# Eighteen convolution taps as fp32 products with diagonals, 64-row projection products, ternary weights by rounding, and a new order of all engines

## The diff under test

Three things are computed in another way, and the lists of calls of all four engines are in a new order.

Convolution: five blocks (256, 256, 512, 512 and 512 pixels) instead of four pairs. `PE_TAPS` says how many of the last taps of a block TensorE makes, as products of a 128 x 128 diagonal of the tap's weights with the shifted image: none, nine, three, three, three. ScalarE makes the nine diagonals. VectorE's first tap of a block adds the sum from PSUM; block 1 is copied by ScalarE. The convolution's bias no longer goes into the accumulator but, through the projection, into the projection's bias.

```diff
+PE_TAPS = (0, 9, 3, 3, 3)
+                def conv_bias():
...
+                    mm(psK[1][:, 0:D], bias_cols[:], proj[:, 0, :], start=True, stop=False, skip_group_check=True)
+                    mm(psK[1][:, 0:D], two_rows[:], brow[0:1, :], start=False, stop=True, skip_group_check=True).then_inc(S["conv_bias_done"], 1)
+
+                def convolve(b, k):
...
+                    ins = mm(psM[1][:, 0:rows * W].rearrange("p (r w) -> p r w", w=W), diag[:, k, :],
+                             xpad[:, first + dy:first + dy + rows, dx:dx + W], start=(k == 9 - PE_TAPS[b]), stop=(k == 8), skip_group_check=True)
...
+                def diagonal(k):
...
+                    fn(diag[:, k, :], ident[:], ACT.Copy, scale=cols[:, TAPS + k:TAPS + k + 1]).then_inc(S["diag_done"], 1)
+
+                def take_conv(b):
...
+                    fn(conv[:, max(b - 1, 0) % 2, at:at + rows * W], psM[1][:, 0:rows * W], ACT.Copy).then_inc(S["conv_copied"], 1)
...
                     if k == 0:
...
-                        ts(acc, win, cols[:, TAPS:TAPS + 1], cols[:, CONVB:CONVB + 1], ALU.mult, ALU.add).then_inc(S["conv_step"], 1)
...
+                            stt(acc, win, cols[:, TAPS:TAPS + 1], part, ALU.mult, ALU.add).then_inc(S["conv_step"], 1)
+                        else:
+                            ts(acc, win, cols[:, TAPS:TAPS + 1], None, ALU.mult).then_inc(S["conv_step"], 1)
```

```diff
-                        mm(psP[j][:, u * D:(u + 1) * D], conv[:, a // 2 % 2, token:token + P], proj[:, j, :], start=(u == 0), stop=False,
-                           skip_group_check=True)
+                        for j, part in enumerate(halves):
+                            mm(psP[j][:, u * D:(u + 1) * D], conv[part, a // 2 % 2, token:token + P], proj[part, j, :], start=(u == 0), stop=False,
+                               skip_group_check=True)
...
-                            ins = mm(psM[h][:, 0:D], ka[:, a % KR, t, h * P:(h + 1) * P], xa[:, a % XR, t, :],
-                                     start=(a == 0 and n == 0 and t == 0), stop=(a == GA - 1 and n == 2 and t == T - 1), skip_group_check=True)
+                            ins = mm(psM[0][:, h * D:(h + 1) * D], ka[:, a % KR, t, h * P:(h + 1) * P], xa[:, a % XR, t, :],
+                                     start=(a == 0 and n == 0 and t == 0 and h == 0), stop=(a == GA - 1 and n == 2 and t == T - 1), skip_group_check=True)
```

```diff
-                    ts(over16, (w1n, w2n)[i], tern[:, i, 1:2], 0.5, ALU.mult, ALU.is_gt).then_inc(S["compared"], 1)
-                    ts(under16, (w1n, w2n)[i], tern[:, i, 1:2], -0.5, ALU.mult, ALU.is_lt).then_inc(S["compared"], 1)
-                    tt((w1T, w2T)[i][:].rearrange("p a b -> p (a b)"), over16, under16, ALU.subtract).then_inc(S["w16_done"], 1)
+                    ts(w, w, tern[:, i, 1:2], ROUND, ALU.mult, ALU.add).then_inc(S["rounded"], 1)
+                    ts(w, w, ROUND - 1.0, ROUND + 1.0, ALU.max, ALU.min).then_inc(S["clamped"], 1)
+                    fn((w1T, w2T)[i][:].rearrange("p a b -> p (a b)"), (w1n, w2n)[i], ACT.Identity, bias=round_col[:]).then_inc(S["w16_done"], 1)
```

Order: some 300 calls of the lists stand elsewhere. On GpSimd, for one:

```diff
                 low_x(6)
+                low_x(7)
                 normalise(4, 0)
                 normalise(4, 1)
-                low_x(7)
-                power_rms()
...
                 add_q(0, 1)
+                power_rms()
                 weigh_h(0)
```

More of the change, by code:

```diff
@@ L29 @@
 NH = 16
+HALF = 64
 T = 4
@@ L188, in vit_block, with block_rows, vector_taps, vector_done @@
         XCH = (10, 18, 26, 34)
+        def block_rows(b):
+            return (b * GR, GR) if b < 2 else (2 * GR * (b - 1), 2 * GR)
+        def vector_taps(b):
+            return 0 if PE_TAPS[b] == 9 else 9 - PE_TAPS[b]
+        def vector_done(b, k):
+            return sum(vector_taps(i) for i in range(b)) + k + 1
+        def conv_ready(eng, b):
+            if PE_TAPS[b] == 9:
+                eng.wait_ge(S["conv_copied"], sum(PE_TAPS[i] == 9 for i in range(b + 1)))
+            else:
+                eng.wait_ge(S["conv_step"], vector_done(b, vector_taps(b) - 1))
         def last_load(pair):
@@ L246, in _, with project @@
                 mm, tr = nc.tensor.matmul, nc.tensor.transpose
-                def project(a, j):
+                def conv_bias():
+                    pe.wait_ge(S["proj_in"], 16)
+                    pe.wait_ge(S["rows_in"], 32)
+                    pe.wait_ge(S["consts"], 1)
+                    pe.wait_ge(S["bias_cols_done"], 1)
+                    mm(psK[1][:, 0:D], bias_cols[:], proj[:, 0, :], start=True, stop=False, skip_group_check=True)
+                    mm(psK[1][:, 0:D], two_rows[:], brow[0:1, :], start=False, stop=True, skip_group_check=True).then_inc(S["conv_bias_done"], 1)
+                def convolve(b, k):
+                    first, rows = block_rows(b)
+                    dy, dx = divmod(k, 3)
+                    if k == 9 - PE_TAPS[b]:
+                        pe.wait_ge(S[f"x_in{last_load(max(b - 1, 0))}"], 16)
+                        used = [i for i in range(b) if PE_TAPS[i]]
+                        if used and PE_TAPS[used[-1]] == 9:
+                            pe.wait_ge(S["conv_copied"], sum(PE_TAPS[i] == 9 for i in used))
+                        elif used:
+                            pe.wait_ge(S["conv_step"], vector_done(used[-1], 0))
+                    pe.wait_ge(S["diag_done"], k - 9 + max(PE_TAPS) + 1)
+                    ins = mm(psM[1][:, 0:rows * W].rearrange("p (r w) -> p r w", w=W), diag[:, k, :],
+                             xpad[:, first + dy:first + dy + rows, dx:dx + W], start=(k == 9 - PE_TAPS[b]), stop=(k == 8), skip_group_check=True)
+                    if k == 8:
+                        ins.then_inc(S["taps_done"], 1)
+                def project(a):
                     if a == 0:
@@ L469, in token_sums @@
                         ins.then_inc(S["st_done"], 1)
[L471 to L478, removed]
+                convolve(1, 0)
+                conv_bias()
+                convolve(1, 1)
+                convolve(1, 2)
+                project(0)
+                convolve(1, 3)
+                convolve(1, 4)
@@ L479, in _ @@
+                convolve(1, 5)
+                convolve(1, 6)
+                convolve(1, 7)
+                convolve(1, 8)
+                convolve(2, 6)
+                convolve(2, 7)
+                convolve(2, 8)
+                project(1)
+                convolve(3, 6)
+                convolve(3, 7)
+                convolve(3, 8)
+                project(2)
+                convolve(4, 6)
                 transpose_x(0, 0)
                 transpose_x(0, 1)
+                project(3)
@@ L681, in _, with bias_columns @@
                 fn = nc.scalar.activation
+                def bias_columns():
+                    act.wait_ge(S["cols_in"], 16)
+                    act.wait_ge(S["consts"], 1)
+                    for part in range(0, P, 32):
+                        ins = fn(bias_cols[:, part:part + 1], cols[:, CONVB:CONVB + 1], ACT.Copy)
+                    ins.then_inc(S["bias_cols_done"], 1)
+                def diagonal(k):
+                    act.wait_ge(S["cols_in"], 16)
+                    act.wait_ge(S["consts"], 1)
+                    fn(diag[:, k, :], ident[:], ACT.Copy, scale=cols[:, TAPS + k:TAPS + k + 1]).then_inc(S["diag_done"], 1)
+                def take_conv(b):
+                    first, rows = block_rows(b)
+                    at = first % (2 * GR) * W
+                    act.wait_ge(S["taps_done"], sum(PE_TAPS[i] > 0 for i in range(b + 1)))
+                    if b > 2:
+                        for j in range(2):
+                            act.wait_ge(S[f"proj{j}_done"], 2 * (b - 3) + 2)
+                    fn(conv[:, max(b - 1, 0) % 2, at:at + rows * W], psM[1][:, 0:rows * W], ACT.Copy).then_inc(S["conv_copied"], 1)
                 def gelu_y(a, j):
-                    act.wait_ge(S["proj_done"], 2 * a + j + 1)
+                    act.wait_ge(S[f"proj{j}_done"], a + 1)
                     need(act, S["z_done"], 2 * (a - 2) + j + 1)
@@ L725, in add_magnitudes, with ternary @@
                     fn(junk, w, ACT.Abs, accum_out=absum[:, i:i + 1]).then_inc(S["abs_done"], 1)
+                def ternary(i):
+                    act.wait_ge(S["clamped"], i + 1)
+                    fn((w1T, w2T)[i][:].rearrange("p a b -> p (a b)"), (w1n, w2n)[i], ACT.Identity, bias=round_col[:]).then_inc(S["w16_done"], 1)
                 def take_mT():
@@ L792, in _ @@
                 load_constants()
+                diagonal(0)
+                diagonal(1)
+                bias_columns()
+                diagonal(2)
+                diagonal(3)
+                diagonal(4)
+                diagonal(5)
+                diagonal(6)
+                diagonal(7)
+                diagonal(8)
                 gelu_y(0, 0)
@@ L903, in _ @@
                 take_qT(0, 1)
+                ternary(0)
+                ternary(1)
                 take_yT(0, 0)
@@ L949, in _ @@
```

(141 more changed lines are left out.)

656 lines of the change are left out of this document (292 added, 364 removed).

## The computation

```python
# x: (4, 64, 64, 64); D = 256, 16 heads of 16, hidden 1024
y = depthwise_conv3x3(x, conv_w, 'SAME') + conv_b           # 9 taps per channel
y = gelu(y @ proj_w.T + proj_b)                             # 64 -> 256
h = y * rsqrt(mean(y * y) + 1e-4) * norm_w

n = layernorm(h)                                            # attention, linear in the tokens
q, k, v = heads(n @ Wq + bq), heads(n @ Wk + bk), heads(n @ Wv + bv)
q, k = softmax(q, axis=-1), softmax(k, axis=-1)
context = einsum('bhnd,bhne->bhde', k, v)
h = h + ((q @ context) / sum(q * k.sum(tokens)) + q) @ Wo + bo

s = 1 / clip(mean(abs(w)), 1e-5)                            # ternary_quant(w)
wq = clip(round(w * s), -1, 1) / s
f = layer_norm(gelu(layer_norm(layernorm(h)) @ ternary_quant(w1).T + b1))
h = h + f @ ternary_quant(w2).T + b2
```

## Where the time went without the edit

| | before |
|---|---|
| median of 3 runs | 270.06 us (267.62 to 270.31) |
| the profiled execution's own time | 269.42 us |
| its span on the slowest core | 267.7 us |
| busy: TensorE, VectorE | 208.8 us, 229.7 us |
| busy: ScalarE, GpSimd | 168.6 us, 182.7 us |
| mean granted TensorE clock, by core | 0.906 to 0.930 |

### Profiler output for the unedited kernel

One profiled execution on the slowest core, in us unless ns is written; L12 is line 12 of the kernel. 1 busy time (PEld: TensorE's weight loads), 2 busy tenths in 40 slices (PEclk: granted clock), 3 DMA queues, 4 the chain that ended last, 5 costly groups with the idle time before them and its releaser, 6 DMA issues.

```text
span 267.7 us, 4300 instructions; the slowest of 8 cores (263.3 to 267.7 us)
## 1 busy us (share of the span) xinstructions
PE 208.8 (78%) x1442; PEld 156.3 (58%) x1442; DVE 229.7 (86%) x481; ACT 168.6 (63%) x300; POOL 182.7 (68%) x157
## 2 busy tenths in 40 slices
PE   0460647867698989994879999999997899698891
PEld 0240435746476767883768757775686467554670
DVE  2999997997999999895799999996988669938995
ACT  0143396899499978931230899977795586529600
POOL 4046867689498989999087699496957638466530
PEclk9997595995799999999999999998999599959987
DMA  7973000000000000000000000000020000200013
GB/s 171 227 264 140 1 0 4 0 1 2 0 1 0 2 1 2 0 2 0 0 2 1 0 2 0 2 0 0 1 82 0 0 2 1 78 2 1 0 40 118
DMA packets 4106, 7.73 MB, mean 29 GB/s; under 512 B 498, under 2 KB 2548, under 8 KB 3828
## 3 DMA queue, kind: packets, MB, share of 16 engines
q1 hardware_dynamic: 3216, 5.61, 6.8%
q10 hardware_dynamic: 868, 1.86, 2.5%
HBM read 5.36 MB, written 2.10 MB: 28 GB/s over the span
## 4 chain that ended last, share of the span: by engine, by line
DVE 34%; PE 25%; POOL 15%; ACT 13%; issue 9%; DMA 2%; DVEq 0%; ACTq 0%; POOLq 0%
DVE conv L1327 8%; PE psP L437 6%; DVE late L1536 4%; POOL k_lo L1086 4%; PE psK L294 4%; POOL e_keys L1081 4%; DVE e_keys L1526 3%; POOL x_lo L1071 3%; PE psP L467 3%; PE psM L447 2%; DVE stA L1335 2%; PE psK L410 2%; ACT xn L702 2%; ACT late L763 2%; DMA cols<-in_cols 2%
## 5 line engine op out<-in xcount | busy, mean ns | idle before, releaser
L1125 POOL TENSOR_TENSOR late<-late,e_keys 128x512 f32<-128x512 f32 x23 | 33.2, 1445 | 15.0 <-ACT e_keys L776 13.5
L257 PE MATMUL psP<-proj,conv 128*128 128x256 f32 x64 | 22.4, 485 | 26.0 <-DVE conv L1327 23.0
L763 ACT ACTIVATE late<-psP,b1c,gelu_scale 128x512 f32<-128x512 f32 x32 | 24.7, 771 | 17.8 <-PE psP L437 17.7
L1327 DVE SCALAR_TENSOR_TENSOR conv<-xpad,cols,conv 128x512 f32<-128x512 f32 (+1 forms) x40 | 32.9, 822 | 0.7
L1526 DVE SCALAR_TENSOR_TENSOR e_keys<-late,g2c,x_lo 128x512 f16<-128x512 f32 x32 | 28.7, 915 | 3.9 <-ACT x_lo L770 3.8
L447 PE MATMUL psM<-w2T,x_lo 128*128 128x256 f16 x128 | 31.2, 286 | 0.8 <-DVE e_keys L1526 0.8
L257 PEld LDWEIGHTS psP<-proj,conv 128*128 128x128 f32 x64 | 13.9, 240 | 29.7 <-DVE conv L1327 14.9
L447 PE MATMUL psM<-w2T,e_keys 128*128 128x256 f16 x128 | 31.2, 286 | 0.0
L294 PE MATMUL psK<-wqk_hi,xT_hi 128*128 128x256 f16 x80 | 23.7, 296 | 2.3 <-ACT xT_lo L708 1.4
L294 PE MATMUL psK<-wqk_lo,xT_hi 128*128 128x256 f16 x80 | 23.6, 295 | 0.0
L294 PE MATMUL psK<-wqk_hi,xT_lo 128*128 128x256 f16 x80 | 23.5, 294 | 0.0
(11 more groups left out here) (182 smaller groups left out, 620.4 us busy)
## 6 DMA issues: line engine op xcount, KB each, us to landing
late<-in_w SPq DMA_DIRECT2D x2, 1024.0 KB, 6.2
out<-y SPq DMA_DIRECT2D x6, 256.0 KB, 2.1
xpad<-in_x SPq DMA_DIRECT2D x3, 264.0 KB, 10.0
late<-in_wqk ACTq DMA_DIRECT2D x1, 512.0 KB, 10.5
out<-y SPq DMA_DIRECT2D x4, 128.0 KB, 1.7
bc<-in_bc ACTq DMA_DIRECT2D x1, 384.0 KB, 7.5
late<-in_last ACTq DMA_DIRECT2D x1, 384.0 KB, 12.6
xpad<-in_x SPq DMA_DIRECT2D x1, 330.0 KB, 4.2
```

The source lines that it names most:

```text
L257: mm(psP[j][:, u * D:(u + 1) * D], conv[:, a // 2 % 2, token:token + P], proj[:, j, :], start=(u == 0), stop=False, skip_group_check=True)
L763: fn(g[:, c % GB, :], psP[c % 2][:], ACT.Gelu, scale=gelu_scale[:], bias=b1c[:, c:c + 1]).then_inc(S["g_done"], 1)
L1125: tt(s12[:, 1, :], s12[:, 1, :], sq[:, c % SB, :], ALU.add).then_inc(S["sum_done"], 1)
L1327: stt(acc, win, cols[:, TAPS + k:TAPS + k + 1], acc, ALU.mult, ALU.add).then_inc(S["conv_step"], 1)
```

## Forecast, written ahead of the run

VectorE was taken to bound the kernel during the convolution, until 70 us, and GpSimd to be busy throughout 100 to 115 us. 270 - 8 (taps) - 2 (power) = 260 us, 8 in 10 between 253 and 267.

## Measured

Faster: a run takes 6.8% less time than it did.

| | before | after |
|---|---|---|
| median | 270.19 us (4 runs) | 253.18 us (4 runs) |
| lowest | 267.62 us | 250.53 us |
| the profiled execution's own time | 269.42 us | 250.53 us |
| its span on the slowest core | 267.7 us | 248.8 us |
| busy: TensorE, VectorE | 208.8, 229.7 us | 208.9, 212.9 us |

The ratio of after to before is 0.9319, 95% interval 0.9199 to 0.9438: 6.8% faster, 270.19 x 0.9319 = 251.8 us. (Two of the four runs after, 274.97 us among them, were disturbed by a slower clock; the ratio leaves them out, the median does not, and lies higher for that.)

The account below looks back on a forecast made before the run.

Parts of the forecast that it names:

- VectorE bounds the front, and the taps free 13.5 us of it: Convolution, until 70 us: VectorE sets the pace; moving 18 taps to TensorE frees 13.5 us, costing TensorE 13.1 us.
- The second pair of groups is done some 6 us sooner: Front: the second convolution pair, which reached TensorE only at 28.43 us, should finish some 6 us sooner.
- 8 us at the end of the taps: End of the convolution: taps finish about 8 us sooner, the last later ones gaining only 2 to 4 us more.
- 2 us for moving the power behind the keys: GpSimd stage, 100 to 115 us: moving the 2.85 us power behind the keys gives up to 2.9 us, 2 counted.
- The new order of the second half is worth 0, give or take 3: Second half of the kernel: the new order of calls was put at 0 us, give or take 3.
- Ternary weights by rounding bring 0 to 1 us: Ternary chain: VectorE saves some 3 us, but first attention waits are elsewhere, so 0 to 1 us.
- Products over 64 rows may overlap, up to half of 22.4 us: TensorE products over 64 rows, in the array's two halves: may overlap, up to half of 22.4 us, mostly off the path.
- The strongest way to the other side: Front: lower clock, GpSimd pacing, ScalarE's ternary copies delaying the first attention tile: 271 us; no chance of its own given.

## Looking back

### Why the prediction was half right

The forecast was 260 us (253 to 267), an 8 us gain at the convolution and 2 on GpSimd; measured were 251.8 us by the ratio to before. The direction was right, the gain nearly twice as large. What failed is the second half of the kernel, where the new order had been put at 0 and was worth about 6 us; the 2 us forecast between the taps and the key sum were 4.3. The main cause of the measured outcome is the new order of calls, which turns the VectorE time that 18 taps on TensorE set free into time at the end. With the new computations in the old order the kernel took 274.3 us, 1.9% more than before; with the new order and all taps on VectorE 267.1 us, 0.8% less; with both, 6.8% less. In the front neither gained anything without the other; in the second half the new order gains without the taps too (5.1 us from the key sum to the fourth tile's last h2 with all taps on VectorE).

- **VectorE bounds the front, and the taps free 13.5 us of it.** Right, a little low. The taps fell from 36.0 to 19.7 us of VectorE, 16.3 us, and with them put back the last tap ended at 75.1 us instead of 61.5. TensorE paid 15.9 us for them; 13.1 had been estimated.
- **The second pair of groups is done some 6 us sooner.** Wrong. Its projection started at 28.43 us before and at 30.13 after, each on its slowest core. The taps were to go into time in which TensorE idles, but its idle time at the start is closed to them: the first diagonals from ScalarE are there at 10.09 us. From then on TensorE has the second block's nine fp32 taps, the products of the bias and of the first group and three more taps in a row, busy for 9.91 of the microseconds from 10 to 20, and VectorE's next tap has to wait for the sum until 23.6 us (VectorE is busy for 3.43 us from 10 to 20). What came sooner was the first group's statistics, which the new order puts in front of this tap: the first normalised group was copied at 29.8 us instead of 36.4. With the new computations in the old order it was copied at 40.4 us, and VectorE waited 9.8 us for one sum of taps.
- **8 us at the end of the taps.** The size was right (8.5 us), by luck, for the reason was not: the prediction gave it to the taps alone. With the new computations in the old order the taps ended at 70.1 us, as before (70.0). With the lists reordered over the first 30 us they ended at 66.5, over the first 62 us at 61.5. With the new order and all taps on VectorE they ended at 75.1. It takes both.
- **2 us for moving the power behind the keys.** Too small: from the end of the taps to the key sum 4.3 us went. The GpSimd stage was read rightly: with the old order in it, and the power of 2.86 us in the middle, the key sum came 5.7 us later than in the changed kernel (118.8 against 113.1 us). But the order of the other calls of the stage changed with it, and the power was not moved by itself, so its share stays open. TensorE, busy for all of the 20 us from 80 on, ends the stage now.
- **The new order of the second half is worth 0, give or take 3.** This is the term that failed, a term put at nothing without a reason: between the key sum and the end 6.4 us went. With the old order of the second half put back alone the kernel took 257.2 us, 5.9 us more. The step from the third tile to the fourth was 31.5 us so and is 25.2 now. The trace of the kernel before has a cause of it that could have been read ahead, for 3.7 us on the slowest core: a step of 2.92 us on VectorE stands between the two halves that TensorE waits for; TensorE idles for 2.03 us, and its eight products then take 3.60 us at a granted clock of 0.50, where the changed kernel has no wait and 1.90 us at 1.00. These calls were not moved by themselves, so the rest of the 5.9 us, and their exact share, stay open. The rows of before, the last one a window (length, then busy us by engine, then the granted clock):

```profile
204.79 2.92 DVE L1526 SCALAR_TENSOR_TENSOR e_keys<-late,g2c,x_lo 128x512 f16<-128x512 f32 x1
207.63 0.74 DVE L1513 SCALAR_TENSOR_TENSOR x_hi<-psX,g1c,x_hi 128x512 f16<-128x512 f32 x1
```
```profile
208.43 3.60 PE L437 MATMUL psP<-x_hi,w1T 128*128 128x512 f16 x8 [2.03 <-DVE x_hi L1513]
```
```profile
208.00:212.00 4.00, 3.57 (x9) 1.35 (x10) 2.45 (x10) 1.41 (x2) 2.90 (x3) 0.50 0.00 0
```

- **Ternary weights by rounding bring 0 to 1 us.** It saved 3.75 us of VectorE (8.75 before, 5.00 after), near the 3 that had been read; what that alone brings at the end no run shows. But it was not neutral to the order: in the old kernel with the new order of the second half TensorE waited 1.98 us for w2 ahead of the first output product, the step from the key sum to the first tile's last h2 took 19.9 us instead of 16.8, and the whole kernel stayed at 269.6 us (ratio 0.9974, interval 0.9935 to 1.0014). In the changed kernel, where ScalarE writes w2, there is no such wait, and the step takes 17.0 us.
- **Products over 64 rows may overlap, up to half of 22.4 us.** They did: 12.4 us for the same 64 records, at a mean of 519 ns for one against 485 before, so that the gain is overlap and not shorter products. What the Trainium skill says in TensorEngine Tiling (Array Packing), Theoretical Speedup, up to 2x for a contraction of 64 rows or fewer, agrees with it (22.4 / 12.4 = 1.8).
- **The strongest way to the other side, a lower clock and GpSimd as the pace of the front (271 us).** It did not come: the granted clock rose (0.906 to 0.930 before, 0.932 to 0.953 after), while TensorE idled for 39.9 us of the span instead of 58.9. That low activity throttles the array, and activity releases it, is also what the Trainium skill has in TensorE: Matmul & The Clock Gate, What's actually happening; the half-clock products behind the 2.03 us wait agree. But the danger of a slower kernel was real: the new computations without the new order were 1.9% slower, with a granted clock of 0.68 from 40 to 60 us where before had 0.83. GpSimd was not the pace there, with 9.76 us of work in these 20.

What stays open: how the 5.9 us of the second half divide among its calls; what the 64-row products and the ternary computation bring by themselves, which no run parts from the rest; which calls between 30 and 62 us matter most (3.5% were won there by all of them together), and how fast an order searched for the taps on VectorE would be. In the kernel with the taps put back they stood right behind the others of their block, in an order found for something else. In the same way the old order with the new computations is a forced fit for TensorE's taps; its 1.9% is what this fit gave, not a bound.

### What to carry to other kernels

Work moved from a full engine to an idle one first turns into a wait of the full one, at the place where it needs the result; look in the new program's list for what that engine can do meanwhile, and expect little if there is none. When a change comes with a new order of calls, price the order stage by stage from the old trace: look for an engine that stands idle behind a call which its releaser could have done later, and add what the products behind such a wait lose at half clock. And test order and computation apart in both directions: here the new computations alone gave +1.9%, the new order with all taps on VectorE -0.8%, and both together -6.8%.

### What the runs showed of the hardware

- Behind sixteen products of one column (1.84 us) and a wait of 2.03 us TensorE lost 1.70 us more: eight products of 512 columns took 3.60 us at a granted clock of 0.50, and 1.90 us at 1.00. Over the eight cores each of the kernel before and of the changed one with the old second half they took 3.18 to 3.60 us.
- One VectorE step of 128x512 elements took 2.92 us while GpSimd ran a 128x1024 addition of 2.34 us; the mean of this step in the changed kernel is 0.90 us.
- VectorE's tap that reads PSUM as its third operand took 737 ns on the mean, the plain one 879 ns (some of those beside GpSimd's work).
- An fp32 product with a 128 x 128 diagonal is a tap for 0.48 us per 256 pixels (twelve records, six products, in 2.86 us of TensorE's timeline), and for 0.94 us per 512 (six records, three products, in 2.81 us), where VectorE's took 484 and 879 ns: TensorE is no faster at it, it only had the time.
